# Row sums of a softmax from the accumulator output of ScalarE's exponentials

## The diff under test

The exponential of each head gets an accumulator output, the sum of its 64 results, which is written into the head's column of rs. VectorE's reduction of prob into rs, its semaphore and the wait for it are dropped. The reciprocal waits for the exponentials directly.

```diff
-        sum_ready = sem("sum_ready")
...
                         for h in range(HEADS):
                             i = nc.scalar.activation(prob[:, place(h), :], sim[:, h % 2, (h // 2) * KEYS:(h // 2 + 1) * KEYS], ACT.Exp,
-                                                     bias=off[:, h:h + 1], scale=qsc[:, s % 2, h:h + 1])
+                                                     bias=off[:, h:h + 1], scale=qsc[:, s % 2, h:h + 1],
+                                                     accum_out=rs[:, place(h):place(h) + 1])
                         i.then_inc(exp_ready, 1)
...
                         wait_tile(dve, exp_ready, s)
-                        nc.vector.tensor_reduce(rs[:], prob[:], AX, ALU.add).then_inc(sum_ready, 1)
-                        wait_tile(dve, sum_ready, s)
                         nc.vector.reciprocal(ri[:], rs[:]).then_inc(rinv_ready, 1)
```

## What the kernel has to compute

```python
sim = jnp.einsum('bhwie,bhwje->bhwij', bq, bk2) * QK_SCALE
sim = jnp.where(mask, -jnp.finfo(sim.dtype).max, sim)
attn = jax.nn.softmax(sim, -1)
out = jnp.einsum('bhwij,bhwje->bhwie', attn, bv2)
```

## Where the time went without the edit

| what | value |
|---|---|
| time, median of 3 runs | 784.52 us (784.24 to 793.23) |
| span of the profiled execution, slowest core | 781.9 us |
| span of the other cores | 771.3 to 780.2 us |
| PE busy | 645.4 us (83%) |
| DVE busy | 631.3 us (81%) |
| ACT busy | 485.6 us (62%) |
| POOL busy | 496.2 us (63%) |
| chain that ended last, by engine | PE 33%, DVE 29%, SPq 13%, DMA 10% |
| of it DVE rs (L900) | 4% |

### Its profile

How to read it: one execution, slowest core, us unless ns; L and a number is a source line. 1 busy time by engine, 2 the same in 40 slices (tenths; PEclk the granted TensorE clock), 3 DMA queues, 4 the chain that set the end, 5 groups by cost and what they waited for, 6 DMA issues and landing times.

```text
span 781.9 us, 21021 instructions; the slowest of 8 cores (771.3 to 781.9 us)
## 1 busy us (share of the span) xinstructions
PE 645.4 (83%) x8567; PEld 518.3 (66%) x8567; DVE 631.3 (81%) x1033; ACT 485.6 (62%) x1061; POOL 496.2 (63%) x307
## 2 busy tenths in 40 slices
PE   3127758999999999888887988888989898989765
PEld 1025547887777887777676877766768776767654
DVE  7985587798788999788898689897888897877644
ACT  2403466666776776677766677676677667777511
POOL 3671777687656777677666667766576777666401
PEclk9657898788888889999999999999999999999888
DMA  8101101121411131311311301312211211111110
GB/s 234 38 0 40 50 18 36 28 79 36 116 32 29 34 86 26 106 32 36 86 35 34 111 22 26 92 32 50 95 34 27 75 37 28 33 30 34 36 41 10
DMA packets 58608, 39.61 MB, mean 51 GB/s; under 512 B 8336, under 2 KB 56592, under 8 KB 57744
## 3 DMA queue, kind: packets, MB, share of 16 engines
q1 hardware_dynamic: 57264, 37.47, 18.6%
q10 hardware_dynamic: 1248, 0.79, 0.4%
HBM read 19.43 MB, written 0.33 MB: 25 GB/s over the span
## 4 chain that ended last, share of the span: by engine, by line
PE 33%; DVE 29%; SPq 13%; DMA 10%; issue 3%; POOL 1%; ACT 1%; POOLq 0%; DVEq 0%; ACTq 0%
PE bank L962 15%; DMA pT<-pc 10%; DVE pc L913 7%; SPq L697 7%; SPq L698 6%; DVE prob L904 5%; PE bank L1062 4%; DVE rs L900 4%; DVE ss L806 4%; DVE ss L808 4%; PE bank L973 3%; PE bank L950 3%; DVE flin L893 2%; PE bank L934 1%; PE bank L980 1%
## 5 line engine op out<-in xcount | busy, mean ns | idle before, releaser
L712 POOL TENSOR_TENSOR rn<-ss,neghalf 128x16 f32<-128x16 f32 x60 | 180.2, 3003 | 28.5 <-DVE ss L808 28.5
L789 ACT ACTIVATE prob<-sim,off,qsc 128x64 f32<-128x64 f32 x480 | 145.1, 440 | 29.7 <-DVE off L868 29.5
L962 PE MATMUL bank<-pT,v 128*64 128x128 f32 x960 | 116.1, 409 | 44.4 <-DMA pT<-pc 44.2
L962 PEld LDWEIGHTS bank<-pT,v 128*64 128x64 f32 x960 | 84.2, 171 | 68.2 <-DMA pT<-pc 49.7
L664 POOL TENSOR_TENSOR rot_k<-k_tok,tab 128x1024 f32<-128x1024 f32 x30 | 71.2, 2373 | 85.8 <-DVE k_tok L873 85.8
L950 PE MATMUL bank<-w_hi,xs_hi 128*128 128x512 f32 x180 | 85.4, 474 | 4.1 <-ACT v L795 2.2
L742 ACT ACTIVATE qT<-bank 128x512 f32<-128x512 f32 x60 | 36.0, 603 | 75.8 <-PE bank L934 75.8
L806 DVE TENSOR_REDUCE ss<-sq 128x16 f32<-128x1024 f32 x60 | 72.3, 1204 | 7.1 <-ACT sq L762 7.1
L668 POOL TENSOR_TENSOR rot_k<-k_tok,tab 128x512 f32<-128x512 f32 x60 | 75.4, 1279 | 0.0
L950 PE MATMUL bank<-w_lo,xs_hi 128*128 128x512 f32 x180 | 73.8, 410 | 0.0
L950 PE MATMUL bank<-w_hi,xs_lo 128*128 128x512 f32 x180 | 73.8, 410 | 0.0
(11 more groups left out here) (154 smaller groups left out, 1449.5 us busy)
## 6 DMA issues: line engine op xcount, KB each, us to landing
pT<-pc SPq DMA_DIRECT2D x210, 64.0 KB
w_whole<-wqkv SPq DMA_DIRECT2D x6, 1536.0 KB, 7.4
wo_sb<-wo SPq DMA_DIRECT2D x6, 512.0 KB, 4.5
v_halo<-v SPq DMA_DIRECT2D x96, 32.0 KB, 1.9
w_sb<-w SPq DMA_DIRECT2D x6, 384.0 KB, 4.7
pTh<-pc SPq DMA_DIRECT2D x96, 16.0 KB, 1.8
w_sb<-w2b SPq DMA_DIRECT2D x6, 192.0 KB, 4.5
qk_sb<-qk_rows SPq DMA_DIRECT2D x6, 128.0 KB, 7.6
```

What stands on the lines that cost most here:

```text
L712: nc.gpsimd.tensor_tensor(rn[:, w, :], ss[:, w, :], neghalf[:], ALU.pow).then_inc(rn_ready[w], 1)
L789: i = nc.scalar.activation(prob[:, place(h), :], sim[:, h % 2, (h // 2) * KEYS:(h // 2 + 1) * KEYS], ACT.Exp, bias=off[:, h:h + 1], scale= ...
L962: last = nc.tensor.matmul(turn_ps[h][DH * e:DH * (e + 1), m * P:(m + 1) * P], v[:, a % 4, head * DH:(head + 1) * DH], pT[:, m, :, 2 * h + ...
```

## On the chip

New time over old: 0.9724, so faster.

| what | before | changed |
|---|---|---|
| time, median | 786.12 us | 764.63 us |
| ratio, 95% interval | | 0.9724 [0.9691, 0.9757] |
| span of the profiled execution, slowest core | 781.9 us | 761.4 us |
| spans of the other cores | 771.3 to 780.2 us | 751.3 to 761.0 us |
| VectorE busy | 631.3 us | 599.4 us |

The kernel before was run again beside the changed one, which moved its median from 784.52 to 786.12 us. One of the four runs of the changed kernel, 781.71 us, had a lower TensorE clock on one die and is left out of the ratio. The change makes the kernel 21.5 us faster, 2.8%. Row sums of 30 tiles at 1.15 us of chain each are 34.5 us, so 13 us are missing.

The account below looks back on a forecast made before the run. It took a once-per-tile loop to bound the kernel, with VectorE working without pause in its last stretch. 784.5 - 34.5 for the row sums + 6 for tighter tiles = 756 us, 8 in 10 between 747 and 790.

Parts of the forecast that it names:

- What the change removes: VectorE's last stretch of the once-per-tile loop: row sums leave the chain, 1.13 us and 0.02 us of issue.
- the line's whole share of the chain: VectorE row sums: 4% of the chain, about 31 of 781.9 us; nearly each tile pays, at most 34.5 us gained.
- The price of a read: ScalarE exponentials: handing over each sum estimated at 0.2 us, 3.2 us a tile, from VectorE's smallest ops.
- The 6 us of loss in tighter tiles: Exponentials before the reciprocal: they just fit, but tighter tiles lose some tenths, say 0.2 us mean, 6 us in all.
- The room: From exponentials' end to the reciprocal's possible start: 4.45 and 3.35 us, so a sum is free up to 0.28 and 0.21.
- The way to the other side: ScalarE: each exponential finishes before the next, 0.44 us plus 0.2, 10.2 a tile; about 811 us; slower by over 2%: 0.17.

Follow-up runs that it names:

- The half reduction: Kernel before with VectorE row sums of only 8 of 16 heads, the other sums set to 1 once; ratio 0.9855 [0.9817, 0.9892].

## Review

### Why the prediction was right in its direction and range, and where it missed

It said 756 us, between 747 and 790; measured were 764.63.

- **What the change removes was right.** VectorE's row sums lay on the chain of waits, 1.13 us a tile, and the main cause of the gain is that they are gone from it. With the sums left out altogether the kernel took 761.08 us, with only the accumulator reads added to the kernel before it took 786.46 against 786.66: the whole gain is the removed reduction. With a second reduction put ahead of the first it became 32 us slower.
- **Taking the line's whole share of the chain as gain is the main miss.** The prediction took the row sums' 4% of the chain, 31 us, as a sign that nearly each of the 30 tiles pays them, booked 34.5 us and took 6 off. The gain was 21.5. The loop that goes round once per tile, from the split input through VectorE, the copies and the value matmuls back to it, became 0.67 us shorter (22.09 to 21.42) for 1.24 us of row sums taken out. The largest part of the rest, 0.41 us, came back in the scaling of the probabilities. In some tiles the scaling can end only 1.1 us after GpSimd has added the rotated keys, however early it starts: in one it lasted 2.04 us before, in one of the changed kernel 2.97, and in one with the sums left out altogether 3.29, against 1.22 to 1.26 elsewhere. This was so in 43 of the 192 middle tiles (5 to 28 on 8 cores) before and in 63 after. Without GpSimd's addition no scaling was held.
- **The price of a read was over-sized.** It was put at 0.2 us from VectorE's small operations, 3.2 us a tile; it is 0.09 us, 1.46 us a tile, as the read of 0.19 to 0.28 us overlaps the exponentials on both sides.
- **The 6 us of loss in tighter tiles were right in kind and over-sized.** The reciprocal did come to wait for ScalarE, in 56 of 192 tiles of the changed kernel and for 0.17 to 0.48 us. But the reads cost 3.5 us in all by the medians, and in the middle tiles nothing that shows (21.38 us a tile with them, 21.39 without), as in each of these 56 tiles the scaling behind was held by GpSimd in any case.
- **The room was over-stated.** The two tiles that were read had 4.45 and 3.35 us between the exponentials and the earliest start of the reciprocal. In 43 of 192 tiles it was 1.09 to 1.35 us, so 3.2 us of reads would not have fitted there, and neither did 1.46.
- **The way to the other side**, exponentials that wait for each other's read and take 10.2 us a tile, did not come: they take 6.30.
- **GpSimd's addition alone does not explain what is missing.** After the result it was held to be the whole cause, and without it the change was to bring 28 us or more. It brought 16.4 us (751.71 to 735.34). The scaling then waited for nothing, but the reciprocal waited for the exponentials in 107 of 192 tiles, and the value matmuls did not wait for their input in 73 of 176 tiles, where it had been 10 without the change: TensorE itself was late.

What stays open: without the addition, how much of the loss is the reads' and how much is TensorE's, as no run leaves out sums, reads and addition together. With the addition, 0.11 us a tile in front of the value matmuls is too small to be told from the spread of single executions. The half reduction (11.3 us faster, interval 8.4 to 14.3) did not tell a falling worth from an even one by itself. Where the reads lose their 3.5 us was not tried by a run, and the intervals do not exclude that it is nothing.

### What to carry to other kernels

A line's share of the chain of waits tells where the time goes, and here its removal brought less than that share (21.5 us of 31). Before it is booked, look in several tiles at what the next instruction would meet if it were issued that much earlier: here work of another engine that holds it until a fixed moment, an input that comes no earlier, or a queue that is still busy. Two tiles were not enough to see the room: every fourth or fifth was of another kind. Moving small reductions into ScalarE's accumulator output costs a read per instruction. Here that was free where VectorE was held anyway, and it was on the way as soon as that hold was gone.

### What the runs showed of the hardware

- The accumulator output of an ACTIVATE is an instruction of its own, 0.19 to 0.28 us long; with exponentials of 64 elements it lengthens the pitch by 0.09 us only.
- A scaling of 128x1024 with both inputs in SBUF, 1.22 to 1.26 us alone, lasted up to 2.97 us in the changed kernel and 3.31 in the one without sums, each time ending 1.08 or 1.09 us after GpSimd's addition. A reduction of the same 1024 elements beside the same addition took its 1.21 us.
- A clamp of 128x16, 0.17 us alone, took up to 2.37 us in the slowest core of the kernel before and 0.82 once GpSimd's addition was gone.
- GpSimd's operation behind the addition took 3.90 us instead of 2.91 where the scaling had got in ahead of it.
